# The opening of a second attention stage in another order, its first strips read back by halves, and its eight bodies written out

## What was changed

The fill of `ks` with ones moves from ahead of the mixing to behind it, in the place of the fill of `qs` with zeros; the latter goes to ScalarE, as two copies of a zero column, 64 partitions by 4112 each. On GpSimd the block mask `dm` is built while it waits for the first mix, and the scaling of the output weights with the clearing of semaphores comes after the low parts and class blocks of image 0 instead of ahead of them. The strips of image 0 are read back by halves of the heads, in the order queries 0 to 7, keys 0 to 7, queries 8 to 15, keys 8 to 15; heads 0 to 6 wait for the first halves only. The loop over bodies 1 to 4 is written out on GpSimd, ScalarE, VectorE and TensorE.

```diff
--- before.py
+++ after.py
@@ -1638,7 +1638,7 @@
              "e0_ready", "st_ps", "e_ready", "quad_ps", "cx_taken", "sm_out", "sm_in", "rs_ready", "rs_out",
              "rsb_in", "cn_ready", "cc_ready", "proj_ps", "z_added", "fetched", "s2c_in", "m2c_ready", "e2c_ready", "wkc_ready",
              "wct_ps", "wcm_ready", "v2_in", "yc_ps", "dve_go", "pool_go", "pe_go",
-             "at_ready", "got_c", "got_in", "vcomb", "mixed", "pnorm", "normc_ready")
+             "at_ready", "qrows_ready", "half_in", "got_c", "got_in", "vcomb", "mixed", "pnorm", "normc_ready")
     z = {n: sem("fa_" + n, n in ("got_c", "got_in")) for n in names}
 
     ROUNDS_AT = {0: 2, 2: 2, 3: 2, 4: 2, 5: 2, 6: 1, 7: 2, 8: 1}
@@ -1652,12 +1652,8 @@
         return SB + 2 * (j % 2)
 
     def staged(eng, body):
-        body(0, 0, True, True, True, True)
-        with eng.Fori(0, 2) as i:
-            body(2 * i + 1, 1, False, True, True, True)
-            body(2 * i + 2, 0, False, True, True, True)
-        for u in range(5, BATCH):
-            body(u, u % 2, False, u + 1 < BATCH, u + 2 < BATCH, False)
+        for u in range(BATCH):
+            body(u, u % 2, u == 0, u + 1 < BATCH, u + 2 < BATCH, u + 3 < BATCH)
 
     def slots(strips):
         return strips[:, :, 0:LONG].rearrange("r p (h n) -> r p h n", h=NH)
@@ -1710,6 +1706,18 @@
                 else:
                     for i in range(4):
                         sp.dma_start(ks[DH * i:DH * (i + 1), p, 0:LONG].bitcast(F32), src[i // 2]).then_inc(z[read], 16)
+
+            def first_strips_in(part, half):
+                cols = slice(half * LONG // 2, (half + 1) * LONG // 2)
+                src = d["fa_qk"][part, 0][:, :, NH // 2 * half:NH // 2 * (half + 1), :].rearrange("a d h n -> a d (h n)")
+                done = z["half_in"] if half == 0 else z[("q_in", "k_in")[part]]
+                if part == 0:
+                    for i in range(2):
+                        sp.dma_start(qs[2 * DH * i:2 * DH * (i + 1), 0, cols].bitcast(F32), src.rearrange("a d n -> (a d) n")
+                                     ).then_inc(done, 16)
+                else:
+                    for i in range(4):
+                        sp.dma_start(ks[DH * i:DH * (i + 1), 0, cols].bitcast(F32), src[i // 2]).then_inc(done, 16)
 
             def max_rows(u, p, g):
                 sp.wait_ge(z["mt_taken"], 2 * u + g + 1)
@@ -1793,8 +1801,12 @@
             strips_out(0, 0, 0, 1, "ql_ready", "q_out", "q_in")
             strips_out(0, 0, 1, 0, "kh_ready", "k_out", "k_in")
             strips_out(0, 0, 1, 1, "kl_ready", "k_out", "k_in")
-            strips_in(0, 0, 0, "q_out", "q_in")
-            strips_in(0, 0, 1, "k_out", "k_in")
+            sp.wait_ge(z["q_out"], 64)
+            first_strips_in(0, 0)
+            sp.wait_ge(z["k_out"], 64)
+            first_strips_in(1, 0)
+            first_strips_in(0, 1)
+            first_strips_in(1, 1)
             sp.wait_ge(z["vc_ready"], 2)
             sp.dma_start(d["fa_vc"], vc8[:, :]).then_inc(z["vc_out"], 16)
             sp.wait_ge(z["vc_out"], 16)
@@ -1853,6 +1865,12 @@
             step(g.tensor_scalar(w["bqk"][:, 0:KC], w["bqk"][:, 0:KC], 0.25, None, ALU.mult))
             step(g.tensor_scalar(w["bq2"][:, 0:1], w["bq2"][:, 0:1], 0.125, None, ALU.mult))
             pool.sem_inc(z["w_ready"], 1)
+            step(g.memset(dm[:, :, :], 1.0))
+
+            step(g.affine_select(out=dm[:, :, :], in_=dm[:, :, :], compare_op=ALU.is_ge, fill=0.0, base=0,
+                                 pattern=[[128, KC], [-16, NH]], channel_multiplier=1))
+            step(g.affine_select(out=dm[:, :, :], in_=dm[:, :, :], compare_op=ALU.is_ge, fill=0.0, base=15,
+                                 pattern=[[-128, KC], [16, NH]], channel_multiplier=-1))
             pool.wait_ge(z["mixed"], 1)
             step(g.memset(mem["mhalf"][:, 0:2], -0.5))
             reciprocal_deviation(nc, pool, mem, s, (slice(CLS, TILES),))
@@ -1860,16 +1878,6 @@
             pool.sem_inc(z["normc_ready"], 1)
             deviations(0)
             routed_rows(1)
-            pool.wait_ge(z["sig_ready"], 1)
-            step(g.tensor_scalar(w["o"][:, :, :], w["o"][:, :, :], sg[:, 0:1], None, ALU.mult))
-            pool.sem_inc(z["wo_ready"], 1)
-            clear_spent(pool, mem)
-            step(g.memset(dm[:, :, :], 1.0))
-
-            step(g.affine_select(out=dm[:, :, :], in_=dm[:, :, :], compare_op=ALU.is_ge, fill=0.0, base=0,
-                                 pattern=[[128, KC], [-16, NH]], channel_multiplier=1))
-            step(g.affine_select(out=dm[:, :, :], in_=dm[:, :, :], compare_op=ALU.is_ge, fill=0.0, base=15,
-                                 pattern=[[-128, KC], [16, NH]], channel_multiplier=-1))
 
             def base(u):
 
@@ -1941,6 +1949,10 @@
 
             low_parts(0, 0)
             class_blocks(0, 0)
+            pool.wait_ge(z["sig_ready"], 1)
+            step(g.tensor_scalar(w["o"][:, :, :], w["o"][:, :, :], sg[:, 0:1], None, ALU.mult))
+            pool.sem_inc(z["wo_ready"], 1)
+            clear_spent(pool, mem)
             pool.wait_ge(z["sbo_ready"], 1)
             base(0)
             pool.wait_ge(z["xnc_ready"], 1)
@@ -1950,8 +1962,8 @@
             step(g.tensor_copy(vblk[0:NH, 0, :, DH], ident[0:NH, 0:NH]))
             step(g.tensor_copy(vblk[0:NH, 1, :, DH], ident[0:NH, 0:NH]))
             deviations(1)
+            low_maxima(0, 0)
             routed_rows(2)
-            low_maxima(0, 0)
             low_maxima(0, 1)
             class_values(0, 0)
             staged(pool, body)
@@ -1961,6 +1973,10 @@
         def _(act):
             cp = nc.scalar.activation
             cp(sg[:, 1:2], w["lam"][:, :], ACT.Exp, scale=-1.0).then_inc(z["ast"], 1)
+            act.wait_ge(z["const_ready"], 1)
+            for p in range(2):
+                cp(qs[ROWS:P, p, :], v2c[ROWS:P, 0, 0:1].broadcast_to([P - ROWS, LONG]), ACT.Copy
+                   ).then_inc(z["qrows_ready"], 1)
             act.wait_ge(z["normc_ready"], 1)
             normalised(nc, mem, h, CLS, xnc[:, :]).then_inc(z["xnc_ready"], 1)
 
@@ -2162,7 +2178,6 @@
             s(nc.vector.memset(e0T[:, :, :], 0.0))
             s.wait()
             dve.sem_inc(z["const_ready"], 1)
-            s(nc.vector.memset(ks[ROWS:P, :, :].bitcast(F32), 1.0))
             dve.wait_ge(z["ast"], 1)
             s(ts(sg[:, 0:1], sg[:, 1:2], 1.0, None, ALU.add))
             s.wait()
@@ -2214,7 +2229,7 @@
             mix_class()
             mix_all(0)
             s(nc.vector.memset(v[:, :, :, :, DH:STRIP], 0.0))
-            s(nc.vector.memset(qs[ROWS:P, :, :].bitcast(F32), 0.0))
+            s(nc.vector.memset(ks[ROWS:P, :, :].bitcast(F32), 1.0))
             s.wait()
             s(nc.vector.memset(v[:, :, :, :, DH:DH + 1], 1.0))
             s(nc.vector.memset(ks[0:ROWS, :, LONG:LONG + 1].bitcast(F32), 0.0))
@@ -2485,12 +2500,17 @@
                 mm(ps[0:1, SB + 1, 0:TOK], q2[0:R, 0:1], k2[0:R, :], start=True, stop=True).then_inc(z["cq_ps"], 1)
 
             def head_scores(u, p, j):
-                if j == 0:
+                by_halves = isinstance(u, int) and u == 0
+                if by_halves and j == 0:
+                    pe.wait_ge(z["half_in"], 96)
+                if j == (N // 2 - 1 if by_halves else 0):
                     pe.wait_ge(z["q_in"], 32 * (u + 1))
                     pe.wait_ge(z["k_in"], 64 * (u + 1))
+                if j == 0:
                     pe.wait_ge(z["k_taken"], KC * (u + 1))
                     if isinstance(u, int) and u == 0:
                         pe.wait_ge(z["const_ready"], 2)
+                        pe.wait_ge(z["qrows_ready"], 2)
                     pe.wait_ge(z["pc_ready"], u + 1)
                     pe.wait_ge(z["s2row_ready"], u + 1)
                 elif j > 1:
```

## What the kernel has to compute

```python
def _L1_attn_ref(src, in_proj_w, in_proj_b, ...):
    qkv = src @ in_proj_w.T + in_proj_b
    q, k, v = jnp.split(qkv, 3, axis=-1)          # 16 heads of 16 channels
    ...
    scores = jnp.einsum('bhqd,bhkd->bhqk', q, k) / math.sqrt(dh)
    attn = jax.nn.softmax(scores, axis=-1)
    ctx = jnp.einsum('bhqk,bhkd->bhqd', attn, v)
    ...
    dense_output = ctx @ out_proj_w.T + out_proj_b
    Q = src @ Qp_w.T + Qp_b
    K = src @ Kp_w.T + Kp_b
    V = src @ Vp_w.T + Vp_b
    QK = jnp.einsum('bqr,bkr->bqk', Q, K) / math.sqrt(R)
    aw = jax.nn.softmax(QK, axis=-1)
    kk = max(1, int(s * 0.2))
    topv, topi = jax.lax.top_k(aw, kk)
    ...
    sig = jax.nn.sigmoid(lam)
    fused = sig * dense_output + (1.0 - sig) * sparse_output
```

## Baseline

| | before |
|---|---|
| time, median of 3 runs | 1235.53 us (1228.27 to 1238.64) |
| the profiled execution | 1230.95 us |
| its span in the trace | 1229.2 us |
| granted TensorE clock, mean | 0.918 |
| busy: TensorE, VectorE, ScalarE, GpSimd | 1004.0, 760.2, 383.7, 470.5 us |
| second attention starts (its first instruction) | about 468 us |
| first head scores of image 0 | 524.49 us |
| end of its eighth body, roughly | about 900 us |

### Profiler output for the unedited kernel

One profiled execution on the slowest core, in us unless ns is written; L12 is line 12 of the kernel. 1 busy time (PEld: TensorE's weight loads), 2 busy tenths in 40 slices (PEclk: granted clock), 3 DMA queues, 4 the chain that ended last, 5 costly groups with the idle time before them and its releaser, 6 DMA issues. The chain is left out here.

```text
span 1229.2 us, 21876 instructions
## 1 busy us (share of the span) xinstructions
PE 1004.0 (82%) x6656; PEld 736.5 (60%) x6656; DVE 760.2 (62%) x1865; ACT 383.7 (31%) x943; POOL 470.5 (38%) x576
## 2 busy tenths in 40 slices
PE   0157888898999992487988888988679999699998
PEld 0145777486777771254665566665449998466665
DVE  7984666564322226376786777777714776387884
ACT  0142333112222221133444343444304443223221
POOL 4982001146000004512342242330125777378885
PEclk9987999857999996778999989999879999699999
DMA  9902600033111111634643634633231000000000
GB/s 316 344 17 102 241 0 0 1 116 134 61 58 59 60 53 35 119 80 73 123 106 74 122 106 71 123 99 54 82 104 80 0 0 1 0 1 17 17 17 18
DMA packets 66590, 94.85 MB, mean 77 GB/s; under 512 B 9176, under 2 KB 58792, under 8 KB 65232
## 3 DMA queue, kind: packets, MB, share of 16 engines
q1 hardware_dynamic: 63312, 85.48, 26.1%
q0 software_dynamic: 3200, 8.43, 2.2%
HBM read 53.28 MB, written 40.34 MB: 76 GB/s over the span
## 5 line engine op out<-in xcount | busy, mean ns | idle before, releaser
L1505 PE MATMUL ex_ps<-we_raw,ex_xT 128*128 x320 | 117.5, 491 | 0.0
L2259 DVE TENSOR_REDUCE fa_nm<-fa_ps 128x2 f32<-128x514 f32 x128 | 83.0, 690 | 46.9 <-PE fa_ps L2500 46.7
L2048 ACT ACTIVATE fa_eT<-fa_ps 128x512 f32<-128x512 f32 x128 | 72.8, 590 | 65.3 <-PE fa_ps L2559 63.4
L3344 PE MATMUL qf_ps<-qf_wg,qf_xT 128*128 128x352 f32 x272 | 91.9, 484 | 1.4 <-ACT qf_xT L3137 1.4
L2500 PE MATMUL fa_ps<-fa_ks,fa_qs 126*128 126x258 f32 x256 | 63.5, 354 | 26.5 <-DMA fa_ks<-fa_qk_rows 15.7
L451 PE MATMUL tk_ps<-tk_u,tk_qb 64*32 64x64 f32 x1024 | 23.7, 267 | 70.8 <-POOLq L318 56.8
L1419 DVE COPY ex_hT<-ex_ps 128x384 f32<-128x384 f32 x40 | 22.3, 558 | 92.5 <-PE ex_ps L1514 92.4
L2559 PE MATMUL fa_ps<-fa_qs,fa_ks 128*128 128x256 f32 x256 | 64.3, 346 | 15.6 <-ACT fa_eT L2048 13.9
L3344 PEld LDWEIGHTS qf_ps<-qf_wg,qf_xT 128*128 128x128 f32 x272 | 51.4, 198 | 31.1 <-issue 8.4
L1505 PEld LDWEIGHTS ex_ps<-we_raw,ex_xT 128*128 128x128 f32 x320 | 55.4, 193 | 22.1 <-issue 1.1
L2927 PE MATMUL ff_ps<-ff_xT,wg_f 128*128 128x128 f32 x544 | 66.0, 282 | 3.2 <-ACT ff_xT L2826 3.2
(11 more groups left out here) (506 smaller groups left out, 2371.6 us busy)
## 6 DMA issues: line engine op xcount, KB each, us to landing
x_rows<-tk_zero SPq DMA_DIRECT2D x8, 2176.0 KB, 17.5
we_raw<-in_L_ffn_W SPq DMA_DIRECT2D x24, 384.0 KB, 8.4
fa_qs<-fa_qk_rows SPq DMA_DIRECT2D x16, 514.0 KB, 8.5
fa_ks<-fa_qk_rows SPq DMA_DIRECT2D x32, 257.0 KB, 10.4
ex_xin<-x_rows SPq DMA_DIRECT2D x40, 128.0 KB, 2.0
y_rows<-ex_y SPq DMA_DIRECT2D x40, 128.0 KB, 1.7
fa_rsb<-fa_rs_rows SPq DMA_DIRECT2D x32, 132.0 KB, 2.8
fa_qk_rows<-fa_qhl SPq DMA_DIRECT2D x32, 128.5 KB
```

Source lines behind the costliest of these rows:

```text
L1505: last = mm(ps[:, bank + t % 2, 0:HD], xT[:, t % 2, k, :], raw[:, ds(e, 1), m, k * HD:(k + 1) * HD], start=(k == 0), stop=(k == KC - 1))
L2048: cp(eT[:, j % 8, :], ps[:, ST + j % 2, :], ACT.Exp).then_inc(z["e_ready"], 1)
L2259: nc.vector.tensor_reduce(nm[:, :, j], ps[:, b:b + 2, 0:TOK], AX.X, ALU.max, negate=True).then_inc(z["max_done"], 1)
L3344: last = mm(ps[:, GB + 2 * g + a, 0:HALF], xT[:, k, :], wg[:, g, k, a * HALF:(a + 1) * HALF], start=(k == 0), stop=(k == KC - 1))
```

## On the chip

Change in run time: -1.6%.

The changed kernel took 1211.46 us, the median of 10 runs (1205.15 to 1217.72), beside 1230.51 us for the kernel before, also the median of 10 (1225.56 to 1238.64). The ratio of the times is 0.9839 with a 95% interval of 0.9804 to 0.9873: 1.6% faster, about 19 us by the medians. The profiled execution took 1212.44 us with a span of 1210.7 us, 18.5 us shorter than the span before, at the same mean granted clock of 0.918.

The account below looks back on a forecast made before the run. The prediction took one chain as setting the end: gathered rows, mixing, projection, split, strips to HBM and back, first heads. Opening about 11 us plus loop 1 to 2 us, about 12.5 off 1235.5, gave 1223 us, range 1213 to 1233.

Parts of the forecast that it names:

- The starting point: Whole kernel before the change: taken as 1235.5 us, from which about 12.5 us, 1.0%, were to come off.
- mixing, projection and split about 2.5 us sooner: Opening, image 1's chain: one fill moved to idle ScalarE brings mixing, projection and split about 2.5 us sooner.
- The low keys, "at about 496": Opening, GpSimd: with weight scaling and semaphore clearing moved behind, low keys are ready at about 496 instead of 501.65.
- the last strips "5 to 6 us sooner": Opening, strips read back from HBM: with the low keys earlier, the last strips come back 5 to 6 us sooner.
- The transfers themselves do not shrink: Opening, strip reading: transfers keep their length; TensorE had idled 15.7 us for the key strips.
- Seven heads before the rest lands, "another 5.5 us": Opening, first heads: reading by halves lets seven heads run before the rest lands, hiding about another 5.5 us.
- The sum of the opening: Opening, from gathered rows to first heads: its savings together come to about 11 us.
- The loop, "1 to 2 us in all": Loop over bodies: writing them out saves 1 to 2 us; 47.7 us across the return against 44.3 us.
- The strongest way to the other side: Written-out bodies: new-code fetch stalls of 2.5 us for each of four cost 10 us against gain 6, giving 1240 us.
- That rival's other half: Opening, strip reading, same 1240 us case: the halves of the strips land hardly sooner than the whole.

## Looking back

### Why the direction was right and the range missed

The main cause of the gain is the shorter opening of the second attention: from the stage's first instruction to the first turned scores of image 0 it took 70.2 us before and 55.9 us after, 14.3 us (13.0 us are left at the next common mark, in body 0), where the medians differ by 19 us. With the opening alone changed and the loop kept, the kernel already took 1214.9 us beside 1228.5, a ratio of 0.9895. Faster by over 1% was given a chance of 0.50, and it came; the size was 12.5 us forecast against 19. The direction was right by the mechanism that was named, a shorter opening; the range missed by three errors of one sign, the base, the transfers and the loop.

**The starting point.** The prediction took its 12.5 us off a median of three runs, 1235.5 us. Over ten runs the same kernel stands at 1230.5. Of the 11.5 us between the forecast of 1223 and the measured 1211.5, this is 5.0. The range's low end of 1213 was 22.5 us below a base that was itself 5 us too high, so it lay only 17.5 us below the median of ten runs, less than the gain.

**"mixing, projection and split about 2.5 us sooner"**: right, 3.0 us by the marks, and 3.1 us when both fills went back to VectorE. ScalarE did its fill in 7.1 us; before, it had stood idle for 14.2 us at that place. Taking a fill of 6.9 us out of VectorE's way brought only 3.0 us, because the mixing then waits for its gathered rows: VectorE idles 4.6 us for them in the changed kernel.

**The low keys, "at about 496", and the last strips "5 to 6 us sooner"**: the keys were right (ready at 493.75, or 495.5 counted from the stage's start of before), the landing was not. The keys' low parts started 6.3 us sooner after the stage's start (25.85 us after it instead of 32.2). Of this, 3.1 us are the fill and 2.8 us came back when GpSimd scaled the weights first again; the move of the block mask was not tried alone. But the last strips landed 9.6 us sooner, 46.7 us after the stage's start instead of 56.3.

**"The transfers themselves do not shrink"** is the step that failed. The reading of the strips of image 0, from the issue of the first to the heads that wait for the last, shrank from 20.1 to 16.1 us, and from the low keys to that landing from 24.1 to 20.9. Read whole, with all else as changed, the reading takes 18.9 us and the last strips land 2.1 us later. With the four gathers of image 2's rows back inside the reading they land 0.9 us later. The prediction looked only at the length of the wait, 15.7 us, and took it for a constant; the windows of the same trace had 3.0 MB moved in the reading, of which the strips are 2.1. That the gathers lengthen it, by about 1 us, is shown by halves and whole; that they do so by taking turns on the DMA engines was not tried by itself. The Trainium skill, in "DMA: Bandwidth & Descriptors", under "Queues, rings and completion order", has each DMA engine take turns between the queues that have work for it. The 16.1 and 17.2 us agree with that and do not prove it. Behind the landing the gathers' part is not to be seen in the turned scores (0.3 us), because TensorE's granted clock over the last heads was 0.50 in the changed kernel and 1.00 with the gathers put back.

**Seven heads before the rest lands, "another 5.5 us"**: right. From the last landing to the turned scores it took 13.9 us before and 9.2 after, and 14.3 in the changed kernel with whole strips: the overlap of the first seven heads with the reading is worth 4.7 to 5.1 us. With the 2.1 us of earlier landing the reading by halves is the largest single term, 7.2 us at the turned scores, where 5.5 had been counted.

**The sum of the opening**: 11 us forecast, 14.3 measured, which is 9.6 for the landing (5.5 forecast) and 4.7 for the overlap (5.5 forecast). The parts taken one by one give 3.1 for the fills, 2.6 for GpSimd's order, 7.2 for the halves and 0.3 for the gathers, 13.2 together; about 1 us belongs to none alone. These hold at the turned scores, in one trace each. At body 0's copy the same four are 3.4, 0.1, 4.2 and -1.9 us, of 13.0, since the low clock of 0.50 to 0.66 around the turned scores was there in the changed kernel and not in all of the others. The order of the terms by size is firm for the halves and the fills; for the other two it is not.

**The loop, "1 to 2 us in all"**: low. VectorE stood for 2.96 us at the return of the loop, before the first search for maxima of body 3, on an instruction that waited for nothing in the profile. That stop is in both kernels with the loop and in none of the six profiled kernels with written-out bodies. Writing out the bodies measured 2.2 us in the kernel before (ratio 0.9982), and putting the loop back about 7 us in the changed one (0.9895 against 0.9839); the first interval holds zero and the two of the second overlap. Most of that spread is the granted clock, which the times follow run by run. An estimate from all 91 runs whose clock is on record, with one slope for all (6.7 us for each 0.01 of mean clock) and each kernel at its own level, gives for the loop at equal clock 4.3 us in the kernel before (3.1 to 5.4) and 5.7 us in the changed one (4.4 to 7.1). So the loop cost about 5 us where 1 to 2 were counted; 3 us of it are the stop, and the rest has no cause shown.

**The three together**: the base 5.0 us, the opening 3.3 us and the loop about 3 us by that estimate make up, roughly, the 11.5 us between forecast and result.

**The strongest way to the other side**, new code fetched at 2.5 us a body, did not occur. Writing out the bodies alone, in the kernel before, added no stop put down to issue on any engine, and the time did not rise (1224.1 beside 1228.5 us). That rival's other half, halves landing hardly sooner than the whole, was wrong as well: heads 0 to 6 began at 507.1 us and the rest had to wait for the second halves until 513.2.

### What to carry to other kernels

A base of three runs with a spread of 10 us is no base for a forecast of 12: quote the gain as a ratio, and widen the range by the uncertainty of the base. When a change reorders a stretch in which one engine waits for transfers, price the wait by what is moved in it and by when its first useful part lands, not by its length: reading operands in the order of their use and in halves was worth 7.2 us here, in one trace each, up to the first turned scores, more than all reordering of the engines' work (5.7 us). Where the whole time scatters by 0.5%, count single terms in the trace from a mark that the change does not touch, count them at two marks, and set the granted clock of the stretch beside each: 7.2 us at one mark were 4.2 at the next. And compare whole times at like clocks; that brought 2.2 and 7 us for the same loop to 4.3 and 5.7.

### What the runs showed of the hardware that had not been expected

**The same strips, read by halves, took less time.** The strips of one image, 2.1 MB, were read in 18.9 us as two transfers of 514 KB and four of 257 KB, and in 16.1 us as twelve of half the size. A whole key transfer of 257 KB takes 9.9 us from issue to landing, the median over all images of the kernel that reads whole; the eight halves of 128.5 KB in the changed kernel have a median of 5.7. The Trainium skill has a rule the other way in "DMA: Bandwidth & Descriptors", under "Bandwidth": batch transfers to at least 1 MiB. No transfer of these strips is that large, so the rule itself is not put to the test; but in this range smaller was not slower: with several transfers in flight the halves moved 150 GB/s and the whole 134. Size, number and order changed together, since by halves the second query strips are in flight beside the keys; which of them gives the higher rate was not tried. Nor was why the rate behind the issue of the key strips is 99 GB/s whole and 130 by halves.

**The granted clock moves single bodies by 3 us, in places that change from kernel to kernel.** Bodies with the same 294 to 297 matmuls take 43.5 to 44.3 us at a granted clock of 1.00, 44.3 to 45.5 us at 0.95 to 0.97, and 47 to 48 at 0.90 or less; the loop's return, below, is the one exception. The windows between the copies of two bodies of the changed kernel (stretch, length, busy times with numbers of instructions of TensorE, its weight loads, VectorE, ScalarE and GpSimd, then the granted clock, 1.00 being 2.4 GHz throughout, the DMA engines' busy share and GB/s):

```profile
560.30:607.60 47.30, 42.90 (x296) 29.52 (x295) 34.24 (x91) 19.26 (x47) 15.32 (x21) 0.90 0.47 98
607.60:652.70 45.10, 40.66 (x296) 27.67 (x295) 33.87 (x90) 19.09 (x45) 14.25 (x21) 0.95 0.48 101
...
741.80:785.30 43.50, 39.24 (x297) 26.14 (x295) 33.87 (x90) 19.19 (x46) 12.19 (x18) 1.00 0.48 101
```

And before, where the body across the loop's return is the one that is long at full clock:

```profile
620.10:664.40 44.30, 39.30 (x296) 26.22 (x294) 33.80 (x90) 19.14 (x46) 15.10 (x21) 1.00 0.49 105
664.40:712.10 47.70, 39.59 (x296) 26.29 (x294) 34.12 (x90) 19.12 (x47) 15.32 (x21) 1.00 0.48 97
712.10:759.40 47.30, 42.79 (x296) 29.57 (x295) 34.42 (x90) 19.26 (x47) 15.57 (x22) 0.90 0.48 97
```

Two bodies of before look alike by length, 47.7 and 47.3 us, and have different causes: in the first the clock is full and VectorE stood 2.96 us at the loop's return, in the second TensorE's busy time grew from 39.6 to 42.8 us. The prediction had noted both lengths and could not tell them apart, for want of this column. The whole time follows the clock in the same way, and most of the 12 to 16 us by which runs of one kernel scatter goes with it: among the runs of the changed kernel the fastest, 1205.15 us, had a mean clock of 0.929 and the slowest, 1217.72 us, 0.916; among 28 runs of the kernel before, the fastest, 1223.04 us, had 0.925 and the slowest, 1239.00 us, 0.905. What moves the clock from run to run is not shown.

**A loop's return stops one engine.** Between the kernels with and without the loop, the lists of waits from the first body on differ in one long stop put down to issue, VectorE's of 2.96 and 2.89 us; ScalarE and GpSimd, which have the same loop, have none. Besides the stop, a looped body seems a little longer at full clock: the two that lie inside the loop took 44.3 us each (one in either kernel with the loop), the written-out ones 43.5 to 43.8. Two bodies are few, and no cause is shown.
